# Expert outputs summed on GpSimd and turned once per pass, and a third bank for decays and scans

### Which function is being tuned?

```python
def ffn(x):                                    # E = 8 experts, H = 512, top K = 2
    gate = x @ W_gate
    kth = top_k(gate, 2)[0][..., -1:]
    mask = softmax(where(gate >= kth, gate, -inf))
    h = relu(einsum('bsd,edh->bseh', x, W1) + b1)      # every expert for every token
    y = einsum('bseh,ehd->bsed', h, W2) + b2
    return (y * mask[..., None]).mean(axis=-2)

def mixer(x):                                  # 256 inner channels, 16 states
    xb, z = split(x @ in_proj_w)
    xb = silu(causal_depthwise_conv(xb, conv_w, conv_b))
    dt, b, c = parts(xb @ x_proj_w); dt = softplus(dt @ dt_proj_w + dt_proj_b)
    state = exp(dt * a) * state + dt * b * xb  # a scan along the tokens
    y = sum_over_states(state * c)
    return ((y + D_param * xb) * silu(z)) @ out_proj_w

x = x + 0.5 * ffn(layernorm(x))
x = x + mixer(layernorm(x))
x = x + 0.5 * ffn(layernorm(x))
```

### What does the change do?

The eight scaled expert outputs of a pass are no longer added up by TensorE in `yt_ps`. The first goes into `y_sum`, the others into a ring of three `y_part` buffers, and GpSimd adds each of those to `y_sum` (a new step `add`, 56 in all); one turn per pass then goes through `side_ps`, and the addition to x reads it from there. The bank `yt_ps` becomes a third `d_ps`, and decays and scans go round the three banks. The step that adds epsilon to the variance moves from VectorE to GpSimd, and the mean is subtracted instead of being negated first. The step lists of all five queues are new; they are left out below.

```diff
--- before.py
+++ after.py
@@ -58,7 +58,6 @@

         f_stat = sb("f_stat", [P, TT, 6])
         f_mv = sb("f_mv", [P, TT, 2])
-        f_var = sb("f_var", [P, TT])
         f_rstd = sb("f_rstd", [P, TT])
         f_xT = sb("f_xT", [P, T])
         f_norm = f_xT[:, :].rearrange("p (t d) -> p t d", d=D)
@@ -76,11 +75,12 @@
         mask_bc = sb("mask_bc", [P, E, T])
         NHB = 4
         hid = sb("hid", [P, NHB, T])
-        y_part = sb("y_part", [P, 2, T])
+        NYP = 3
+        y_part = sb("y_part", [P, NYP, T])
+        y_sum = sb("y_sum", [P, T])

         m_stat = sb("m_stat", [P, TT, 6])
         m_mv = sb("m_mv", [P, TT, 2])
-        m_var = sb("m_var", [P, TT])
         m_rstd = sb("m_rstd", [P, TT])
         m_xhi = sb("m_xhi", [P, T], f32r)
         m_xlo = sb("m_xlo", [P, T], f32r)
@@ -112,9 +112,8 @@

         z_ps = [pb("z_ps0"), pb("z_ps1")]
         ye_ps = [pb("ye_ps0"), pb("ye_ps1")]
-        d_ps = [pb("d_ps0"), pb("d_ps1")]
+        d_ps = [pb("d_ps0"), pb("d_ps1"), pb("d_ps2")]
         side_ps = pb("side_ps")
-        yt_ps = pb("yt_ps")

         ld_x = [sem(f"ld_x{b}") for b in range(B)]
         ld_w1 = [sem(f"ld_w1_{e}") for e in range(E)]
@@ -136,7 +135,7 @@
         f_mturned, f_mcopied = sem("f_mturned"), sem("f_mcopied")
         mask_out, mask_in = sem("mask_out"), [sem(f"mask_in{c}") for c in range(E // 2)]
         f_up, f_relu, f_down = sem("f_up"), sem("f_relu"), sem("f_down")
-        f_scaled, f_acc, f_epi = sem("f_scaled"), sem("f_acc"), sem("f_epi")
+        f_scaled, f_added, f_back, f_epi = sem("f_scaled"), sem("f_added"), sem("f_back"), sem("f_epi")

         m_ln, m_pow, m_normed = sem("m_ln"), sem("m_pow"), sem("m_normed")
         m_turned, m_hi, m_lo = sem("m_turned"), sem("m_hi"), sem("m_lo")
@@ -161,7 +160,7 @@

         STEPS = dict(
             sp=dict(a="mask_out", b="mask_in", c="bc_out", d="b_in", e="c_in", f="store"),
-            pool=dict(a="norm", b="mnorm", c="inject", d="sum", e="gather", f="join"),
+            pool=dict(a="norm", b="mnorm", c="inject", g="add", d="sum", e="gather", f="join"),
             act=dict(a="w1_high", b="xcopy", c="vec", d="gexp", e="maskT", f="relu", g="mixer_weights", h="m_xhi", i="evac",
                      j="tap0", k="silu_u", l="silu_z", m="proj", n="dtlin", o="exp", p="log", q="skip", r="decay0", s="decay1"),
             pe=dict(a="turn", b="vec", c="gate", d="mask", e="unit", f="tr", g="mturn", h="inproj", i="xproj", j="dtproj",
@@ -171,27 +170,27 @@
         ...
@@ -202,7 +201,7 @@
                 seen[letter] += 1

         def side_bank(st, n):
-            if st in ("turn", "gate", "mask", "mturn", "xproj", "outproj"):
+            if st in ("turn", "gate", "mask", "mturn", "xproj", "outproj", "tr"):
                 return True
             if st == "inproj":
                 return n >= 2 * NH or n == NH
@@ -225,7 +224,12 @@
                 return m_proj, n + 1
             if st == "dtproj":
                 return m_soft, SOFTS * (n // NH) + n % NH + 1
+            if st == "tr":
+                return f_epi, n + 1
             return m_epi, n + 1
+
+        def d_bank(h, n):
+            return d_ps[(NH * n + h) % len(d_ps)]

         def summed(i):

@@ -326,22 +330,30 @@
             nc.gpsimd.memset(xpad[:, :, :, 0:TAPS - 1], 0.0).then_inc(const_set, 1)
             pool.wait_ge(const_set, 2)

-            def normalise(src, mv, var, rstd, norm, ln, power, norm_free, normed, n):
-                pool.wait_ge(ln, 3 * n + 3)
-                nc.gpsimd.tensor_tensor(rstd[:, :], var[:, :], neg_half[:, :], ALU.pow).then_inc(power, 1)
-                pool.wait_ge(power, n + 1)
+            def normalise(src, mv, rstd, norm, ln, power, norm_free, normed, n):
+                pool.wait_ge(ln, 2 * n + 2)
+                nc.gpsimd.tensor_scalar(rstd[:, :], mv[:, :, 1], EPS, None, ALU.add).then_inc(power, 1)
+                pool.wait_ge(power, 2 * n + 1)
+                nc.gpsimd.tensor_tensor(rstd[:, :], rstd[:, :], neg_half[:, :], ALU.pow).then_inc(power, 1)
+                pool.wait_ge(power, 2 * n + 2)
                 if n > 0:
                     pool.wait_ge(norm_free, n)
                 for t in range(TT):
                     ins = nc.gpsimd.tensor_scalar(norm[:, t, :], src[:, t, :], mv[:, t, 0:1], rstd[:, t:t + 1],
-                                                  ALU.add, ALU.mult)
+                                                  ALU.subtract, ALU.mult)
                 ins.then_inc(normed, 1)

             for st, n in steps("pool"):
+                if st == "add":
+                    g, e = n // (E - 1), n % (E - 1) + 1
+                    pool.wait_ge(f_scaled, E * g + e + 1)
+                    if e > 1:
+                        pool.wait_ge(f_added, n)
+                    nc.gpsimd.tensor_tensor(y_sum[:, :], y_sum[:, :], y_part[:, n % NYP, :], ALU.add).then_inc(f_added, 1)
                 if st == "norm":
-                    normalise(xres[:, n % B, :, :], f_mv, f_var, f_rstd, f_norm, f_ln, f_pow, f_gated, f_normed, n)
+                    normalise(xres[:, n % B, :, :], f_mv, f_rstd, f_norm, f_ln, f_pow, f_gated, f_normed, n)
                 if st == "mnorm":
-                    normalise(xres[:, n, :, :], m_mv, m_var, m_rstd, m_norm, m_ln, m_pow, m_dt, m_normed, n)
+                    normalise(xres[:, n, :, :], m_mv, m_rstd, m_norm, m_ln, m_pow, m_dt, m_normed, n)
                 if st == "inject":
                     m, pair = n // S, n // 2
                     if n >= NINJ:
@@ -470,9 +482,10 @@
                     h, m, s_ = int(st[-1]), n // S, n % S
                     if s_ == 0:
                         act.wait_ge(m_dt, m + 1)
-                    if n > 0:
-                        act.wait_ge(m_read[h], n)
-                    nc.scalar.activation(d_ps[h][:, :], dt[:, m % 2, h, :], ACT.Exp,
+                    before = NH * n + h - len(d_ps)
+                    if before >= 0:
+                        act.wait_ge(m_read[before % NH], before // NH + 1)
+                    nc.scalar.activation(d_bank(h, n)[:, :], dt[:, m % 2, h, :], ACT.Exp,
                                          scale=a_neg[:, h, s_:s_ + 1]).then_inc(m_decay[h], 1)

         @block.tensor
@@ -536,15 +549,11 @@
                     nc.tensor.matmul(ye_ps[e % 2][:, :], w2[:, e % E, ht, :], hid[:, v % NHB, :],
                                      start=(ht == 0), stop=(ht == HT - 1)).then_inc(f_down, 1)
                 if st == "tr":
-                    e = n % E
-                    pe.wait_ge(f_scaled, n + 1)
-                    if e == 0 and n > 0:
-                        pe.wait_ge(f_epi, n // E)
+                    pe.wait_ge(f_added, (E - 1) * (n + 1))
+                    side_free(st, n)
                     for t in range(TT):
-                        cols = slice(t * P, (t + 1) * P)
-                        mm = nc.tensor.matmul(yt_ps[:, cols], y_part[:, n % 2, cols], ident[:, :], is_transpose=True,
-                                              start=(e == 0 and t == 0), stop=(e == E - 1), skip_group_check=True)
-                    mm.then_inc(f_acc, 1)
+                        mm = nc.tensor.transpose(side_ps[:, t * P:(t + 1) * P], y_sum[:, t * P:(t + 1) * P], ident[:, :])
+                    mm.then_inc(f_back, 1)
                 if st == "mturn":
                     pe.wait_ge(m_normed, n + 1)
                     side_free(st, n)
@@ -594,21 +603,18 @@

         @block.vector
         def _(dve):
-            def variance(src, stat, mv, var, ln, normed, n):
+            def variance(src, stat, mv, ln, normed, n):
                 if n > 0:
                     dve.wait_ge(normed, n)
                 nc.vector.memset(unused[:, :], 0.0)
                 for t in range(TT):
                     ins = nc.vector.bn_stats(stat[:, t, :], src(t))
                 ins.then_inc(ln, 1)
-                dve.wait_ge(ln, 3 * n + 1)
+                dve.wait_ge(ln, 2 * n + 1)
                 nc.vector.memset(unused[:, :], 0.0)
                 for t in range(TT):
                     ins = nc.vector.bn_aggr(mv[:, t, :], stat[:, t, :])
                 ins.then_inc(ln, 1)
-                dve.wait_ge(ln, 3 * n + 2)
-                nc.vector.tensor_scalar(var[:, :], mv[:, :, 1], EPS, None, ALU.add)
-                nc.vector.tensor_scalar(mv[:, :, 0], mv[:, :, 0], -1.0, None, ALU.mult).then_inc(ln, 1)

             def per_token(v, j):
                 return v[:, :, j:j + 1].to_broadcast([P, TT, E])
@@ -631,7 +637,7 @@
                         dve.wait_ge(ld_x[n], 16)
                     else:
                         dve.wait_ge(m_epi, n - B + 1)
-                    variance(lambda t: xres[:, n % B, t, :], f_stat, f_mv, f_var, f_ln, f_normed, n)
+                    variance(lambda t: xres[:, n % B, t, :], f_stat, f_mv, f_ln, f_normed, n)
                 if st == "xlow":
                     dve.wait_ge(f_hi, n + 1)
                     dve.wait_ge(f_copied, n + 1)
@@ -668,16 +674,20 @@
```

(46 more changed lines are left out.)

### What does the profiler show before the change?

The page is one execution under the profiler, slowest core; times in us unless marked ns, Lnnn a source line. Parts: engine busy times, 40 slices in busy tenths (PEclk is TensorE's granted clock), DMA queues, the critical chain, the costliest instruction groups (busy, mean ns, idle before and its releaser), DMA issues.

```text
span 532.2 us, 6152 instructions
## 1 busy us (share of the span) xinstructions
PE 496.9 (93%) x1825; PEld 304.6 (57%) x1825; DVE 367.5 (69%) x626; ACT 337.6 (63%) x532; POOL 267.6 (50%) x198
## 2 busy tenths in 40 slices
PE   3999998999899999899999687999997999999997
PEld 2666655656565556466456354465664666666664
DVE  2343134498799799999899999898979989331102
ACT  3464449866579986567996466878655666344442
POOL 2200220285783589757739964666978674520000
PEclk9999999899999999999999979899998999999999
DMA  7830010768984858969895676879768997006100
GB/s 235 233 129 1 0 42 11 271 195 250 266 185 94 208 154 268 245 135 207 180 264 212 164 159 136 189 156 302 255 144 203 251 273 150 1 0 187 33 0 22
DMA packets 33086, 85.25 MB, mean 160 GB/s; under 512 B 4134, under 2 KB 12764, under 8 KB 33052
## 3 DMA queue, kind: packets, MB, share of 16 engines
q1 hardware_dynamic: 25564, 57.58, 34.0%
q0 software_dynamic: 7488, 27.27, 26.2%
HBM read 56.13 MB, written 1.44 MB: 108 GB/s over the span
## 4 chain that ended last, share of the span: by engine, by line
PE 56%; DVE 15%; issue 13%; ACT 8%; POOL 4%; DMA 3%; DVEq 0%; POOLq 0%; ACTq 0%
PE ye_ps L536 26%; PE z_ps L525 21%; DVE d_ps L708 8%; PE yt_ps L545 3%; DVE read L721 3%; POOL inject L355 2%; DMA y_odd<-read 2%; ACT d_ps L475 2%; ACT hid L414 2%; DMA u<-read 1%; PE side_ps L504 1%; PE side_ps L573 1%; DVE y_part L673 1%; PE side_ps L583 1%; ACT L443 1%
## 5 line engine op out<-in xcount | busy, mean ns | idle before, releaser
L536 PE MATMUL ye_ps<-hid,w 128*128 128x512 f32 x512 | 265.2, 600 | 3.8 <-DVE y_part L673 3.8
L414 ACT ACTIVATE hid<-z_ps,vec_cols 128x512 f32<-128x512 f32 x256 | 171.3, 683 | 101.0 <-PE z_ps L525 100.1
L355 POOL TENSOR_TENSOR inject<-dtu,b_bc 128x1024 f32<-128x1024 f32 x64 | 160.1, 2596 | 44.3 <-DVE dtu L703 35.1
L525 PE MATMUL z_ps<-f_xhi,w_hi 128*128 128x512 f32 x256 | 175.3, 685 | 4.3 <-ACT hid L414 3.8
L708 DVE TENSOR_TENSOR_SCAN d_ps<-d_ps,inject 128x512 f32<-128x512 f32 x128 | 154.4, 1221 | 12.8 <-ACT d_ps L475 10.3
L475 ACT ACTIVATE d_ps<-xpad,a_neg 128x512 f32<-128x512 f32 x128 | 87.0, 688 | 62.5 <-DVE read L721 57.3
L536 PEld LDWEIGHTS ye_ps<-hid,w 128*128 128x128 f32 x512 | 97.1, 190 | 28.6 <-issue 4.5
L673 DVE SCALAR_TENSOR_TENSOR y_part<-ye_ps,vec_cols,mask_bc 128x512 f32<-128x512 f32 x64 | 47.3, 742 | 90.7 <-PE ye_ps L536 67.7
L525 PE MATMUL z_ps<-f_xlo,w_hi 128*128 128x512 f32 x256 | 102.7, 401 | 0.1
L525 PE MATMUL z_ps<-f_xhi,w_lo 128*128 128x512 f32 x256 | 101.6, 397 | 0.0
L721 DVE TENSOR_TENSOR read<-d_ps,c_bc 128x512 f32<-128x512 f32 x120 | 80.5, 685 | 10.5 <-DMA u<-read 1.9
(11 more groups left out here) (101 smaller groups left out, 337.5 us busy)
## 6 DMA issues: line engine op xcount, KB each, us to landing
mask_bc<-mask_dram SPq DMA_DIRECT2D x32, 512.0 KB, 7.1
b_bc<-bc_dram SPq DMA_DIRECT2D x32, 512.0 KB, 5.6
c_bc<-bc_dram SPq DMA_DIRECT2D x32, 512.0 KB, 6.0
u<-read POOLq DMA_DIRECT2D x28, 512.0 KB, 6.1
y_odd<-read POOLq DMA_DIRECT2D x24, 512.0 KB, 6.6
w<-in_L_ffn_W_dram SPq DMA_DIRECT2D x4, 512.0 KB, 6.8
b_bc<-in_L_ffn_W_dram SPq DMA_DIRECT2D x6, 256.0 KB, 5.8
xres<-in_L_attn_x_dram SPq DMA_DIRECT2D x4, 256.0 KB, 5.3
```

The lines of the kernel that those rows point to most:

```text
L355: nc.gpsimd.tensor_tensor(inject[:, n % NINJ, :, :], dtu[:, m % 2, :, :], bcast, ALU.mult).then_inc(m_inject, 1)
L414: nc.scalar.activation(hid[:, n % NHB, :], z_ps[n % 2][:, :], ACT.Relu, bias=vec_cols[:, i:i + 1]).then_inc(f_relu, 1)
L525: mm = nc.tensor.matmul(z_ps[n % 2][:, :], w[:, i // HT, cols], v[:, g % 2, :], start=(k == 0), stop=(k == 2))
L536: nc.tensor.matmul(ye_ps[e % 2][:, :], w2[:, e % E, ht, :], hid[:, v % NHB, :], start=(ht == 0), stop=(ht == HT - 1)).then_inc(f_down, 1)
```

### How long did it take before?

| | us |
|---|---|
| median of 3 runs (lowest, highest) | 533.67 (532.51, 535.59) |
| the profiled execution: its time / its span in the trace | 533.99 / 532.2 |
| busy in that span: TensorE matmuls (PE) | 496.9 |
| VectorE (DVE) | 367.5 |
| ScalarE (ACT) | 337.6 |
| GpSimd (POOL) | 267.6 |

### Did it help?

Run time went up by 0.93%.

The changed kernel takes 539.26 us (median of 4 runs, 536.7 to 543.65) against 533.98 us (532.51 to 535.59) for the kernel before on the same chip: a ratio of 1.0093, 95% interval 1.0052 to 1.0133. It is slower by about 5 us, not faster by 20. The profiled execution after took 538.76 us, with a span of 536.6 us.

The account below looks back on a forecast made before the run. The prediction took TensorE to set the end over most of the span: 29 us saved less 9 lost to GpSimd in the middle and the tail is 20 us, hence 514 us, range 499 to 530.

Parts of the forecast that it names:

- 29 us of TensorE time saved: On TensorE, 56 of 64 turns go: 25 to 32 us leave the full engine, taken as 29.
- 9 lost: On GpSimd in the middle and at the tail: adds queued between injections lengthen the stretch, 9 us off the gain.
- the cost of GpSimd's adds: On GpSimd: 56 adds, 67 us in all beside 267.6 us busy, delaying injections in the middle and lengthening the tail.
- The step that failed first: TensorE, busy 496.9 of 532.2 us, sets the end over most of the span; 25 to 32 us leave it.
- The add: One 128x512 add on GpSimd: estimated 1.19 us, half of a 128x1024 add's 2383 ns.
- The last add at the end: At the tail, only the last add lengthens the time, by some 1.2 us.
- The layernorm: Its small variance step moves from VectorE to GpSimd; no size was given.
- The third bank: Between decays and scans: ScalarE writes a decay ahead, taking some handover waits out of the middle; no size given.
- The stated way to the other side: On GpSimd, 40 of 56 adds delay injections by 1.19 us: 48 added against 29 saved, about 552 us; slower 0.11.

### Why was the prediction wrong?

It forecast 514 us, by 29 us of TensorE time saved less 9 lost; measured were 539.3. Two of its steps failed: most of the gain on TensorE did not come, and the cost of GpSimd's adds, which it let arise only where injections stand behind them and at the tail, arose mainly on VectorE, for which it had no term.

**The sum, as measured.** The kernel before with 56 of its 64 turns left out took 524.0 us against 535.5: TensorE's relief is worth 11.5. The changed kernel with its adds cut to one column took 526.6: the rest of the change (step lists, third bank, layernorm, the turn through the shared bank) costs 2.6 net, which the intervals of these two runs do not separate from nothing. With the whole adds it took 539.3: they cost 12.7. So 11.5 are gained and 15.3 lost, 3.8 net against the 535.5 of that session (5.3 against the 534.0 measured beside the changed kernel). Of the 25 us between forecast and measurement 17.5 are gain that did not come, and 6.3 a larger loss.

**The main cause is the 12.7 us of GpSimd's adds, and the larger part of it is VectorE being held up.** An operation of VectorE with two SBUF operands did not get through while GpSimd read SBUF in instruction after instruction. The product that forms the routing mask, 0.19 us at its shortest, took 5.48 beside an add, an injection and an add. With each add replaced by three memsets of about equal length in all, which read nothing, GpSimd was about as busy (303.5 us between 102 and 457 us, 300.6 with the adds), the mean of that product fell from 1354 to 516 ns and that of the small subtraction ahead of the routing softmax from 828 to 207, VectorE lost 11 us of busy time, and the kernel took 531.6 us: 7.7 of the 12.7 went with the reading. The adds had closed the gaps of GpSimd's list in which VectorE got through.

Three instructions make up most of the time that VectorE was held. Beside the 5.48 us at 250.61 there are 4.75 us of the subtraction at 333.20 and 4.20 us of a mask product at 421.22. Each ended within 0.1 us of the end of a GpSimd add or injection, and what stood behind it on VectorE began only then. They also ate what the change had given VectorE: the 24 operations of the layernorm that left it had taken 14.9 us, most of it by being held in their turn, and yet its busy time stayed (367.5, 366.5 us). VectorE's scans, which read one operand from PSUM and one from SBUF, were not held: the 128 took 1.20 to 1.23 us each.

The Trainium skill, in "SBUF — State Buffer", section "Who interferes with whom", states that a VectorE instruction with two SBUF inputs contends with a GpSimd instruction that reads SBUF and not with one that only writes it. The traces agree: 5.48 us beside two adds and the injection between them, 0.19 beside memsets at the same place. Two operands are not the whole condition, though: an addition of epsilon, with one operand in SBUF, took 4.69 us beside injections in the kernel before, and no run here isolates why.

**The step that failed first: that what leaves the fullest engine comes off the time.** The prediction took TensorE, 93% busy, for what sets the end, and 25 to 32 us as its gain; with the turns left out, and GpSimd's and VectorE's work as before, it was 11.5. The work did leave (busy 496.9 us before, 473.8 with the turns left out), but VectorE was 90% busy in the mixers' stretch as well. There, 354.8 us became 350.2 by the missing turns, and over the whole span TensorE's waits for relus and for scalings rose from 3.8 us each to 9.0 and 7.0. With VectorE's scalings cut short instead, 29.7 us of its time, the kernel gained only 7.7. This fits two engines in fixed lists that wait for each other and share the pace; relieving both at once was not tried. The full price shows in the last pass, where TensorE is busy almost without a gap: 7 turns of 0.44 us are 3.1, and the pass went from 51.0 to 47.9 us.

**The add was priced too low, which matters less.** 1.19 us was the estimate; alone it takes 1.26, among other work 1.45 on average, 81 us in place of 67 (some of it overlap with its neighbours in the trace). The last add at the end was sized well: from the last scaling's start to the addition to x it is 1.3 us longer (2.84 against 1.50).

**The layernorm was not priced at all.** GpSimd's operation on 128x128 went from 452 to 795 ns (median) with the subtraction, 17.4 us more in 48. With the layernorm alone put back as before the kernel took 538.7 us, no measurable difference: VectorE's additions of epsilon came back with it and were held in their turn, so what the subtraction costs by itself is open.

**The third bank was expected to take handover waits out.** It did little for VectorE: its waits for a decay fell from 10.3 to 7.7 us. The bank alone was not tried.

**The stated way to the other side named the right engine and the wrong mechanism.** It had injections queue behind adds, for 48 us, and put the time at 552. VectorE's waits for an injection between 102 and 460 us rose only from 2.1 to 5.8 us; the adds mostly struck VectorE's own instructions, which no semaphore shows.

What stays open is whether the net 2.6 us are real and how they divide, and how much of the 12.7 is GpSimd's plain time: 5 us by the medians, unresolved by the intervals.

### What carries over to other kernels?

Before work moves to an idle engine, look in the trace for instructions of its neighbour that take many times their shortest duration: a held instruction shows as busy, not as waiting (here 0.19 us of work as 5.48 us busy). Elementwise work with SBUF operands that moved to GpSimd cost VectorE time as well here, 11 to 14 us, because it closed the gaps in which VectorE had got through. And price a relief by leaving the work out of the old kernel in one run: here it was worth 11.5 us where the work's own duration in the trace said 25 to 32.

### What did the hardware show that was not expected?

- VectorE was held not for one GpSimd instruction but for a run of them: 5.48 us over an add, an injection and an add, 4.69 us for an addition on 128x4 elements in the kernel before, beside three injections in a row. Beside one add standing alone a product of 0.18 us took 0.90.
- GpSimd's two-step operation on 128x128 float32 takes 452 ns as add and multiply, 795 ns (median) as subtract and multiply.
- A GpSimd memset of 1024 columns takes 0.95 us, against 1.26 for an add of 512.
